# Quantiser tails, row maxima and one modulation move from VectorE to GpSimd in a two-layer transformer kernel

## The diff under test

DVE runs six of the nine quantiser steps and hands over by a semaphore; GpSimd runs the last three (add, subtract, multiply by the scale) for the weights, for the first half of the input and for inner tiles 0 and 1. The weights' last three steps now stand in the early list, directly behind the first six. The magic constant is multiplied in at step six, so that the steps where DVE keeps the tail are plain tensor-tensor operations. `maxima` and the modulation of the first input half (`scale_f` 0) also run on GpSimd. The items' places are otherwise unchanged.

```diff
-QUANT_STEPS = 9
-EARLY_QUANT, FIRST_QUANT = 4, 6
+QUANT_STEPS, TAIL, POOL_TAILS = 9, 6, 2
+EARLY_QUANT = 4
...
-    quant = [("quant_w", n) for n in range(FIRST_QUANT)]
+    quant = [("quant_w", n) for n in range(QUANT_STEPS)]
     return [(name, 0) for name in names] + quant[:EARLY_QUANT] + [("split", 0)] + quant[EARLY_QUANT:]
...
-    late = [("quant_w", n) for n in range(FIRST_QUANT, QUANT_STEPS)] + [("late", n) for n in range(len(LATE))] + [("gate0", 0)]
+    late = [("late", n) for n in range(len(LATE))] + [("gate0", 0)]
...
+            def rounded(n, scratch, nb, at, handed, dst, ready):
+
+                qv, qc, qt = quant_tiles(scratch, P, nb)
+                if n == TAIL:
+                    pool.wait_ge(*handed)
+                    step(nc.gpsimd.tensor_tensor(qt, qc, qv, ALU.add))
+                elif n == TAIL + 1:
+                    step(nc.gpsimd.tensor_tensor(qv, qt, qc, ALU.subtract))
+                elif n == TAIL + 2:
+                    nc.gpsimd.tensor_tensor(dst, qv, scale[:, at:at + nb].unsqueeze(2).broadcast_to([P, nb, BLK]), ALU.mult).then_inc(ready, 1)
+
+            def quant_w(n):
+                rounded(n, quant_w_scratch, WCOLS // BLK, 0, (S["wm_ready"], 1), wq4.rearrange("p (b k) -> p b k", k=BLK), S["wq_ready"])
+
+            def quant_x(k):
+                if k < QUANT_STEPS:
+                    rounded(k, quant_x_scratch, TH // BLK, WCOLS // BLK, (S["xm_ready"], 1),
+                            hq[:, 0:NT // 2].rearrange("p i (b k) -> p (i b) k", k=BLK), S["hq_ready"])
+
+            def quant_h(k):
+                i = k // QUANT_STEPS
+                if i < POOL_TAILS:
+                    rounded(k % QUANT_STEPS, quant_h_scratch, I0 // BLK, 0, (S["hm_ready"], i + 1),
+                            hq2[:, i].rearrange("p (b k) -> p b k", k=BLK), S["hq2_ready"])
+
+            def maxima(g):
+                pool.wait_ge(S["s1_red"], 2 * GH * (g + 1))
+                t = slice(half(g // NG)[0], half(g // NG)[-1] + 1)
+                nm = NM[:, t, GH * (g % NG):GH * (g % NG) + GH].rearrange("p i (j b) -> p i b j", b=2)
+                high, low = (NMB[:, g, :, r].rearrange("p i (b j) -> p i b j", b=2) for r in range(2))
+                step(nc.gpsimd.tensor_copy(high, nm))
+                nc.gpsimd.tensor_tensor(low, nm, high, ALU.subtract).then_inc(S["nm_ready"], 1)
+
+            def scale_f(h):
+                if h == 0:
+                    pool.wait_ge(S["g0_ready"], 1)
+                    pool.wait_ge(S["xn_f"], NT // 2)
+                    t = slice(0, NT // 2)
+                    row = lambda r: r.unsqueeze(1).broadcast_to([P, NT // 2, C])
+                    step(nc.gpsimd.tensor_tensor(h2[:, t, :], xn[:, 1, t, :], row(scale_b0), ALU.mult))
+                    nc.gpsimd.tensor_tensor(h2[:, t, :], h2[:, t, :], row(shift_b0), ALU.add).then_inc(S["h2_ready"], 1)
...
-                m = mark(nc.vector.tensor_scalar(qc, qc, 1.0, None, ALU.max))
+                ins = nc.vector.tensor_scalar(qc, qc, 1.0, 1.5 * 2.0 ** 22, ALU.max, ALU.mult)
+                if handed is not None:
+                    ins.then_inc(handed, 1)
+                    yield
+                    return
+                m = mark(ins)
+                yield
+                dst, ready = own_tail
+                dve.wait_ge(S["dve_step"], m)
+                m = mark(nc.vector.tensor_tensor(qt, qc, qv, ALU.add))
                 yield
                 dve.wait_ge(S["dve_step"], m)
-                m = mark(nc.vector.scalar_tensor_tensor(qt, qc, magic, qv, ALU.mult, ALU.add))
-                yield
-                dve.wait_ge(S["dve_step"], m)
-                m = mark(nc.vector.scalar_tensor_tensor(qv, qc, -magic, qt, ALU.mult, ALU.add))
+                m = mark(nc.vector.tensor_tensor(qv, qt, qc, ALU.subtract))
                 yield
                 dve.wait_ge(S["dve_step"], m)
...
-            def maxima(g):
-                dve.wait_ge(S["s1_red"], 2 * GH * (g + 1))
-                t = slice(half(g // NG)[0], half(g // NG)[-1] + 1)
-                nm = NM[:, t, GH * (g % NG):GH * (g % NG) + GH].rearrange("p i (j b) -> p i b j", b=2)
-                high, low = (NMB[:, g, :, r].rearrange("p i (b j) -> p i b j", b=2) for r in range(2))
-                step(nc.vector.tensor_copy(high, nm))
-                nc.vector.tensor_tensor(low, nm, high, ALU.subtract).then_inc(S["nm_ready"], 1)
-
...
+                if n < TAIL:
+                    next(under_way["w"])
...
+                    if h == 0:
+                        dve.wait_ge(S["h2_ready"], 1)
+                        under_way["x"] = quantize(blocks(h2), P, TH // BLK, quant_x_scratch, WCOLS // BLK, handed=S["xm_ready"])
+                    else:
+                        dve.wait_ge(S["hq_ready"], 1)
+                        under_way["x"] = quantize(blocks(h2), P, TH // BLK, quant_x_scratch, WCOLS // BLK, own_tail=(blocks(hq), S["hq_ready"]))
+                if h == 1 or k % QUANT_STEPS < TAIL:
+                    next(under_way["x"])
...
+                    if 1 <= i <= POOL_TAILS:
+                        dve.wait_ge(S["hq2_ready"], i)
+                    if i < POOL_TAILS:
+                        under_way["h"] = quantize(blocks(hh), P, I0 // BLK, quant_h_scratch, handed=S["hm_ready"])
+                    else:
+                        under_way["h"] = quantize(blocks(hh), P, I0 // BLK, quant_h_scratch, own_tail=(blocks(hq2), S["hq2_ready"]))
+                if i >= POOL_TAILS or k % QUANT_STEPS < TAIL:
+                    next(under_way["h"])
 
```

More of the change, by code:

```diff
@@ L256 @@
     wq_ready wd_ready yT_ps yT_ready at_ps
+    wm_ready xm_ready hm_ready xn_f h2_ready
     var_f rstd_f hq_ready hqT_ps hqT_ready gu_ps sg_ready hh_ready hq2_ready hdT_ps hdT_ready dn_ps dn_added
@@ L302, in build @@
         den, Y = sb("den", [P, NT // 2, 4]), sb("Y", [P, NT, C])
-        amax, scale, inv = sb("amax", [P, WCOLS // BLK]), sb("scale", [P, WCOLS // BLK]), sb("inv", [P, WCOLS // BLK])
+        amax, scale, inv = (sb(name, [P, (WCOLS + TH) // BLK]) for name in ("amax", "scale", "inv"))
         fmax, fmin = (sb(n, [P, 2, 8]) for n in ("fmax", "fmin"))
@@ L363, in half, with quant_tiles @@
             return range(h * NT // 2, (h + 1) * NT // 2)
+        def quant_tiles(scratch, n, nb):
+            return tuple(t[0:n, 0:nb * BLK].rearrange("p (b k) -> p b k", k=BLK) for t in scratch)
         def feature_rows(u):
@@ L535, in f_sum @@
                 nc.gpsimd.tensor_scalar(F, F, 3.0e38, EPS_F, ALU.min, ALU.max).then_inc(S["feat_ready"], 1)
-            own = dict(consts=consts, consts2=consts2, rows0=rows0_gates, cols1=cols1_more, gates1=gates1, gate0=gate0, norm_q=power("q"), norm_f=power("f", 2), norm_a=power("a", NT), norm_m=power("m", 2),
+            own = dict(consts=consts, consts2=consts2, rows0=rows0_gates, cols1=cols1_more, gates1=gates1, gate0=gate0, maxima=maxima, scale_f=scale_f, quant_w=quant_w, quant_x=quant_x, quant_h=quant_h, norm_q=power("q"), norm_f=power("f", 2), norm_a=power("a", NT), norm_m=power("m", 2),
                        gate_wo1=gate_wo1, f_shift=f_shift, f_sum=f_sum)
@@ L723, in step, with quantize @@
                 dve.wait_ge(S["dve_step"], mark(ins))
-            def quantize(src, dst, n, nb, scratch, ready, at=0):
-                qv, qc, qt = (t[0:n, 0:nb * BLK].rearrange("p (b k) -> p b k", k=BLK) for t in scratch)
+            def quantize(src, n, nb, scratch, at=0, own_tail=None, handed=None):
+                qv, qc, qt = quant_tiles(scratch, n, nb)
                 amax_b, scale_b, inv_b = (t[0:n, at:at + nb] for t in (amax, scale, inv))
                 wide = lambda t: t.unsqueeze(2).broadcast_to([n, nb, BLK])
-                magic = 1.5 * 2.0 ** 22
                 m = mark(nc.vector.tensor_reduce(amax_b, src, AX.X, ALU.max, apply_absolute_value=True))
@@ L787, in scaled @@
                                                   ALU.subtract, ALU.mult)
-                    if kind != "f":
+                    if kind != "f" or tiles[0] == 0:
                         ins.then_inc(S[f"xn_{kind}"], 1)
@@ L791, in scaled @@
                         m = mark(ins)
-                if kind == "f":
+                if kind == "f" and tiles[0]:
                     dve.wait_ge(S["dve_step"], m)
@@ L845, in quant_w @@
                     dve.wait_ge(S["pad_clear"], 1)
-                    blocks = lambda t: t.rearrange("p (b k) -> p b k", k=BLK)
-                    under_way["w"] = quantize(blocks(raw_w), blocks(wq4), P, WCOLS // BLK, quant_w_scratch, S["wq_ready"])
-                next(under_way["w"])
+                    under_way["w"] = quantize(raw_w.rearrange("p (b k) -> p b k", k=BLK), P, WCOLS // BLK, quant_w_scratch, handed=S["wm_ready"])
+                if n < TAIL:
+                    next(under_way["w"])
             def late(n):
@@ L884, in quant_x @@
                     blocks = lambda t: t[:, half(h)[0]:half(h)[-1] + 1].rearrange("p i (b k) -> p (i b) k", k=BLK)
```

(11 more changed lines are left out.)

## The computation

```python
def fp4_quant_dequant(x):                    # blocks of 16 along the last dim
    xb = x.reshape(shape[:-1] + (shape[-1] // 16, 16))
    scale = jnp.maximum(jnp.max(jnp.abs(xb), axis=-1, keepdims=True) / 6.0, 1e-12)
    idx = jnp.searchsorted(_MID, jnp.abs(xb / scale))
    return (_GRID[idx] * jnp.sign(xb / scale) * scale).reshape(shape)

h = _layernorm(x) * (1 + ca) + sa
x = x + ga * attention(h)                    # softmax(q k^T / sqrt(8)) v, 16 heads
h = _layernorm(x) * (1 + cb) + sb            # the "modulation"
gate, y = fp4_linear(h, w_gate), fp4_linear(h, w_up)      # 128 -> 352, both operands quantised
x = x + gb * fp4_linear(silu(gate) * y, w_down)           # 352 -> 128, both operands quantised
```

## Where the time went without the edit

| what | value |
|---|---|
| time, median of 3 runs | 285.74 us (285.69 to 285.95) |
| the profiled execution: its time, span of its slowest core | 285.54 us, 283.8 us |
| PE busy | 240.0 us, 85% |
| DVE busy | 210.9 us, 74% |
| ACT busy | 140.6 us, 50% |
| POOL busy | 107.1 us, 38% |
| `maxima_turn` on PE, the eight rounds, first and last | 33.3 us and 75.9 us |
| DVE, last three weight steps, 128x1120, lines 750 to 756 | end at 79.3 us |
| DVE, last three steps of the first input half, 128x256 | 87.4 to 88.8 us |
| DVE, one of those steps on an inner tile, 128x352 | 0.52 us |
| POOL, one step of line 522, 128x512 | 1.04 us |

### One profiled run, no edit

How to read it: one execution, slowest core, us unless ns; L and a number is a source line. 1 busy time by engine, 2 the same in 40 slices (tenths; PEclk the granted TensorE clock), 3 DMA queues, 4 the chain that set the end, 5 groups by cost and what they waited for, 6 DMA issues and landing times.

```text
span 283.8 us, 4679 instructions; the slowest of 8 cores (280.2 to 283.8 us)
## 1 busy us (share of the span) xinstructions
PE 240.0 (85%) x1687; PEld 174.8 (62%) x1687; DVE 210.9 (74%) x506; ACT 140.6 (50%) x261; POOL 107.1 (38%) x106
## 2 busy tenths in 40 slices
PE   1598998899896887247969999999979989899993
PEld 0252343333443663036658879898979989789992
DVE  7587879999985899999999865674972454658554
ACT  1625777888874546434356562645422323262320
POOL 4802453000011003588989994987560000100000
PEclk9999999999997999958999999999996999999999
DMA  4999900000000000000000000000000000000000
GB/s 90 235 158 272 296 5 1 4 1 3 3 0 0 5 0 0 0 1 2 0 0 2 1 2 0 0 2 0 2 0 2 1 0 2 0 1 18 2 0 22
DMA packets 9703, 8.06 MB, mean 28 GB/s; under 512 B 3472, under 2 KB 8528, under 8 KB 9680
## 3 DMA queue, kind: packets, MB, share of 16 engines
q1 hardware_dynamic: 9680, 7.76, 10.9%
HBM read 7.46 MB, written 0.26 MB: 27 GB/s over the span
## 4 chain that ended last, share of the span: by engine, by line
PE 59%; DVE 21%; POOL 7%; ACT 5%; issue 4%; DMA 2%; SPq 1%; ACTq 0%; DVEq 0%; POOLq 0%
PE bank L1051 51%; PE bank L1294 3%; POOL left L531 3%; DVE fsum L923 2%; DVE xn L786 2%; ACT right L614 2%; DMA left<-in_L_wmod 2%; DVE right L753 2%; DVE NM L822 2%; POOL left L535 1%; PE bank L1347 1%; DVE fmin L916 1%; DVE fmax L917 1%; DVE right L741 1%; POOL left L522 1%
## 5 line engine op out<-in xcount | busy, mean ns | idle before, releaser
L1051 PE MATMUL bank<-right 128*32 128x256 f32 (+3 forms) x496 | 52.7, 356 | 6.0 <-DVE NM L822 2.2
L822 DVE TENSOR_REDUCE NM<-bank 128x1 f32<-128x512 f32 x64 | 40.5, 682 | 6.8 <-PE bank L1051 6.8
L1051 PEld LDWEIGHTS bank<-right,left 128*128 128x128 f32 x320 | 39.0, 199 | 6.1 <-DVE left L930 3.6
L1051 PEld LDWEIGHTS bank<-right 128*32 128x32 f32 (+2 forms) x496 | 20.0, 102 | 35.1 <-DVE NM L822 9.9
L1051 PE MATMUL bank<-right,left 128*128 128x65 f32 x320 | 39.7, 281 | 1.9 <-DVE left L930 1.9
L614 ACT ACTIVATE right<-bank 128x512 f32<-128x512 f32 x64 | 34.6, 593 | 7.7 <-PE bank L1051 7.5
L531 POOL TENSOR_TENSOR left<-left,frec 128x1024 f32<-128x1024 f32 x16 | 30.5, 1908 | 4.4 <-DVE frec L924 4.3
L1051 PE MATMUL bank<-right,w 128*128 128x256 f32 x128 | 30.6, 382 | 0.3 <-DVE right L1017 0.3
L658 ACT ACTIVATE left<-left 128x1024 f32<-128x1024 f32 x16 | 16.9, 1058 | 24.9 <-POOL left L524 24.9
L1017 DVE TENSOR_TENSOR right<-right,bank 128x256 f32<-128x256 f32 x32 | 13.3, 420 | 18.0 <-ACT right L703 17.9
L703 ACT ACTIVATE right<-bank 128x256 f32<-128x256 f32 x32 | 12.2, 384 | 27.0 <-PE bank L1051 22.2
(11 more groups left out here) (210 smaller groups left out, 413.8 us busy)
## 6 DMA issues: line engine op xcount, KB each, us to landing
w<-in_L_ffn_W SPq DMA_DIRECT2D x2, 1024.0 KB, 12.9
left<-in_L_wmod SPq DMA_DIRECT2D x2, 384.0 KB, 7.8
left<-in_L_attn_Wq SPq DMA_DIRECT2D x1, 512.0 KB, 6.3
left<-in_L_attn_Wk SPq DMA_DIRECT2D x1, 512.0 KB, 7.5
wv<-in_L_attn_Wv SPq DMA_DIRECT2D x1, 512.0 KB, 7.3
wo<-in_L_attn_Wo SPq DMA_DIRECT2D x1, 512.0 KB, 10.0
right<-NMT SPq DMA_DIRECT2D x32, 1.0 KB
xin<-in_L_attn_x SPq DMA_DIRECT2D x1, 256.0 KB, 3.3
```

What stands on the lines that cost most here:

```text
L822: nc.vector.tensor_reduce(NM[:, i, h:h + 1], bank[u % 3][:, :], AX.X, ALU.max, negate=True).then_inc(S["s1_red"], 1)
L1051: return nc.tensor.matmul(o, l, r, start=start, stop=stop)
```

## On the chip

Slower: a run takes 4.7% more time than it did.

| | median | lowest to highest | ratio to before, 95% interval |
|---|---|---|---|
| before | 285.85 us (4 runs) | 285.69 to 291.84 | |
| after | 298.44 us (4 runs) | 297.62 to 300.84 | 1.0469 [1.0396, 1.0541] |

The change costs about 12.6 us. The profiled execution of after took 297.66 us; its slowest core spans 295.7 us (clock 0.942), its fastest 290.0 us (clock 0.955). Before these were 283.8 and 280.2 us. The 291.84 us of before was a run in a slower state that some executions on eight cores show, so the ratio goes by the others.

What follows compares the result with a forecast made beforehand. In layer 0's attention it took VectorE as nearly full (26.29 of 28 us), TensorE close behind, and GpSimd's order as deciding. Terms 8.3 - 0.7 - 1.5 - 0.3 + 0.5 gave plus 6.3 us, 292.0 us, range 289.2 to 295.2.

Steps and rivals of the forecast that it cites:

- direction: The whole kernel was forecast to get slower, by 6.3 us, with a chance of 0.92.
- main mechanism: Layer 0's attention: maxima 0 and 1 queue on GpSimd behind the weights' tail and gates, and TensorE stands still for them.
- forecast shift of 8.3 us at the second transpose: Layer 0's attention: about 2 us of stall at maxima 0, then a wait for maxima 1 until about 47.9 instead of 39.59.
- 1.5 us credited for unloading VectorE in the rounds: Last five or six rounds of layer 0's attention: two instructions fewer on VectorE gain 0.25 to 0.3 us a round.
- 0.7 us for score banks that drain during the stall: Layer 0's attention: the score banks drained while TensorE stands still give some 0.7 us back.
- 0.3 us credited where the weights' tail left VectorE late in the attention: Late attention: VectorE loses 4 us of weights' tail, but TensorE and ScalarE set the pace, so only 0.3 us is gained.
- 0.5 us charged for inner tiles 0 and 1: Inner tiles: GpSimd needs about 0.8 us a step against 0.52 and VectorE waits for shared scratch, costing 0.5 us.
- forecast 6.3: Whole kernel: the summed terms make it 6.3 us slower, at 292.0 us.

## Afterwards

### Why the prediction was wrong

The direction and the main mechanism (short instructions queued behind long ones on GpSimd) held, the size did not: 298.4 us measured, 292.0 predicted, 295.2 the top of the range.

**The main cause.** TensorE stood still for 8.2 us, 2.3 us at the first row maxima's transpose and 5.8 us at the second, because the two 0.2 us instructions that split the maxima stood on GpSimd behind the weights' tail (the last three steps of the weights' quantiser, 7.4 us), the first gates (5.3 us) and the layer-1 gates (6.6 us). With all the same work on GpSimd and only its order changed (gates behind maxima 1, the tail's steps spread behind maxima 2 to 4), both waits vanish and the kernel takes 289.6 us against 286.3: the loss of 12.6 us shrinks to 3.4. Of these 9 us some 0.7 us is a gain of the new order that the kernel before did not have. With only the maxima moved to GpSimd, nothing else, it took 298.0 us, with waits of 6.0 us at the second transpose and 1.6 us at the eighth.

**The forecast shift of 8.3 us at the second transpose.** As a wait it was right: 8.5 us on the two cores whose clock stayed up until then. The step that failed is that it was priced with TensorE at full clock throughout. On the other six, the slowest among them, the granted clock between the waits was 0.74; on the slowest 13 matmuls took 4.40 us in place of 2.76, and since the next gates wait for TensorE, the shift became 10.1 us. The metric takes the slowest of eight cores, so it takes one where this happens.

**The 1.5 us credited for unloading VectorE in the rounds, and 0.7 us for score banks that drain during the stall.** The first did not come, and of the second nothing was seen. Five rounds took 29.40 us before and after, although VectorE did 1.9 us less: behind the place of the maxima it now waits 0.30 us for TensorE. Its 94% busy share was read as the bound. It does hold TensorE up by 0.35 us a round with its reductions, but the maxima were not what TensorE waited for, and VectorE's own timeline already had waits for TensorE in every round (0.31 us ahead of the reductions at 67.64 us, for one). Behind the stall TensorE's clock was at 0.73, and that round took 0.25 us more, not 0.7 less; whether the drained banks gave something that the clock took back is not shown.

**The 0.3 us credited where the weights' tail left VectorE late in the attention.** The number came out, by luck, and the step failed. From the eighth transpose to the second residual add the slowest cores took 17.35 us before and 17.06 after, but before's slowest core was the only one of its eight with a lower clock there (0.90 over the stretch), which cost it 1.3 us. With the clock at 1.00 the stretch took 16.0 us before and 17.0 after: the change made it 1.0 us longer. Why was not isolated. With the weights' last three steps gone from their old place, the items behind them, among them TensorE's transposes of the feed-forward weights, come three places earlier (0.5 us behind the eighth transpose in place of 3.6). The first residual add is already 1.1 us later, counted from the eighth transpose (4.4 us against 3.3), and no moved step of the input half has begun by then, so the loss begins ahead of the work that moved to GpSimd there.

**The 0.5 us charged for inner tiles 0 and 1.** Mis-sized: 1.0 us on the four cores with the clock at 1.00, and 1.7 us on the other four, the slowest among them, with the clock at 0.91. It was summed as a slower engine plus a wait for shared scratch. It left out that the engines slow each other: VectorE's three steps for the second input half took 1.05, 1.03 and 0.89 us beside GpSimd's, against about 0.4 us. With the same work in the better order this stretch, from the second residual add to the first feature minimum, took 18.0 or 18.8 us by core; with the tiles' tails also back on VectorE it was 17.0 us again on all eight, as before.

The wrong terms add up: 1.8 (clock in the shift), 0.95 (banks), 1.5 (rounds) and 1.2 (tiles, 0.7 of it clock) on top of the forecast 6.3 make 11.8 of the 11.9 us that the slowest core grew. That the sum closes hides one pair: 1.0 us lost late in the attention, and 1.3 us of clock loss that only the kernel before had on its slowest core.

**What stays open.** With the gates and the weights' tail in the better order and the tiles' tails back on VectorE, and the maxima, the weights' tail and the first input half still on GpSimd, the kernel takes 1.5 us more than the one before, while its fastest core is level to 0.3 us (279.3 against 279.0 us). The loss of 1.0 us late in the attention is still in it, set off on that core by the 0.7 us that the new order gains. Why TensorE's clock falls on one core and not on another was not isolated. It needs no long wait: in the profiled execution of the kernel before, core 1 had 0.60 between the second transpose and the third with no wait ahead of it, and core 2 had 1.00. Nor was the loss of 1.0 us in the feed-forward at full clock split between mutual slowing and the wait for the shared scratch, since the tails were put back as one.

### What to carry to other kernels

Before a short instruction that another engine waits for is moved to an idle engine, list what stands ahead of it in that engine's queue, with the times at which those items can start: an engine's idle share says nothing about when it is free. Mend the order first; here that was worth 9 us and no work had to move back. A busy share of 94% does not make every instruction of an engine worth removing: here each round had waits of VectorE for TensorE and of TensorE for VectorE's reductions, and taking the maxima, which nobody waited for, off VectorE gave nothing. A stretch is compared on cores with the same granted clock, or the clock is taken for the change. Work moved between VectorE and GpSimd should be priced with both running at once.

### What the hardware showed that was not expected

- GpSimd's cast of eight elements per partition took 0.19 us with VectorE on PSUM reductions and 1.22 us while VectorE ran a two-input instruction of 1120 elements (1.32 us); the subtraction behind it took 1.29 us in place of 0.20. The lock that the Trainium skill describes (SBUF — State Buffer, "SBUF: two separate sides") would have each wait for up to one whole instruction of the other, and that is the size measured.
- In the other direction VectorE's 128x256 additions took 1.05 us instead of 0.41 beside GpSimd's of 0.93 us.
- GpSimd added 1120 elements in 2.55 us where VectorE's combined multiply and add took 1.32, a factor of 1.93. The Trainium skill, page GPSIMD Engine Reference, section "Elementwise — side-by-side cycle accounting", gives a ratio of 1.96 for an addition of 2048 elements; the trace comes close to it.
- After the same wait of 2.3 us TensorE's granted clock was 0.97 and 0.99 on two cores and 0.74 on the other six of the same execution. In the kernel before, without such a wait, it was 0.77 from 33 to 48 us on one core and 1.00 from 33.3 to 46.4 us on another.
